# The softmax's row maxima: their multiplication by the unscale moves from VectorE to ScalarE

### Which function is being tuned?

```python
n = x * rsqrt(mean(square(x), -1) + EPS)
h = n * (w * (1.0 + time_emb @ tw.T))[:, None, :]
q, k, v = h @ Wq.T, h @ Wk.T, h @ Wv.T        # rope on q and k
scores = einsum('bkgsd,bktd->bkgst', qg, k) / sqrt(HD)
attn = softmax(scores, axis=-1)
x = res + einsum('bkgst,bktd->bkgsd', attn, v) @ Wo.T
# then a second adaptive norm and x + (silu(h @ Wg.T) * (h @ Wu.T)) @ Wd.T
```

### What was edited?

ScalarE computes `minus_max` for a half, with its scaled copy, directly ahead of the four exponentials of that half. VectorE only reduces. VectorE's next reduction into the same half of `raw_max` now waits for ScalarE's copy of the sequence before (`max_done`), where it waited for the exponentials of the sequence before (`exp_done`).

```diff
             def exps(t, i):
+                half = slice(HH * i, HH * i + HH)
+                wait(act, raw_max_done, 2 * t + i + 1)
+                nc.scalar.activation(minus_max[:, half], raw_max[:, half], ACT.Copy, scale=unscale[:]).then_inc(max_done, 1)
                 wait(act, max_done, 2 * t + i + 1)
                 wait(act, p_turned, 2 * (t - 1) + i + 1)
                 for h in range(HH * i, HH * i + HH):
@@
                 half = slice(HH * i, HH * i + HH)
                 wait(dve, scores_mm, 2 * t + i + 1)
-                wait(dve, exp_done, 2 * (t - 1) + i + 1)
+                wait(dve, max_done, 2 * (t - 1) + i + 1)
                 nc.vector.tensor_reduce(raw_max[:, half], head_bank(t, i).rearrange("p (h t) -> p h t", t=S), AX.X, ALU.max,
                                         negate=True).then_inc(raw_max_done, 1)
-                wait(dve, raw_max_done, 2 * t + i + 1)
-                nc.vector.tensor_scalar(minus_max[:, half], raw_max[:, half], unscale[:], None, ALU.mult).then_inc(max_done, 1)
```

### What did one profiled run look like?

The page is one execution under the profiler, slowest core; times in us unless marked ns, Lnnn a source line. Parts: engine busy times, 40 slices in busy tenths (PEclk is TensorE's granted clock), DMA queues, the critical chain, the costliest instruction groups (busy, mean ns, idle before and its releaser), DMA issues.

```text
span 243.8 us, 6390 instructions
## 1 busy us (share of the span) xinstructions
PE 233.7 (96%) x2266; PEld 220.8 (91%) x2266; DVE 178.6 (73%) x468; ACT 172.7 (71%) x471; POOL 116.6 (48%) x208
## 2 busy tenths in 40 slices
PE   7889876999999999999999999999999999999995
PEld 5777656998999999999999999999999999999995
DVE  5587968779769787679669766979667975883442
ACT  4689887798948786777768784968777873862230
POOL 0316757968831746166523654165525651343240
PEclk9999999999999999999999999999999999999999
DMA  5894452000010000000010001000010001000001
GB/s 187 267 409 157 131 175 87 3 0 4 1 46 0 3 0 16 31 3 1 3 43 3 0 5 44 3 0 3 0 47 0 3 1 46 0 3 18 28 1 43
DMA packets 6415, 11.06 MB, mean 45 GB/s; under 512 B 1136, under 2 KB 2032, under 8 KB 6256
## 3 DMA queue, kind: packets, MB, share of 16 engines
q1 hardware_dynamic: 5952, 10.32, 12.2%
q10 hardware_dynamic: 432, 0.34, 0.5%
HBM read 8.55 MB, written 2.10 MB: 44 GB/s over the span
## 4 chain that ended last, share of the span: by engine, by line
PE 87%; DVE 4%; ACT 2%; POOL 2%; DMA 2%; issue 1%; SPq 0%; DVEq 0%; POOLq 0%; ACTq 0%
PE mlp_ps L717 20%; PE mlp_ps L719 19%; PE mlp_ps L718 19%; PE half_ps L791 5%; PE half_ps L782 3%; PE half_ps L800 3%; PE bank_b L717 2%; PE bank_a L717 2%; PE bank_a L719 2%; PE bank_a L718 2%; PE bank_b L719 2%; PE bank_b L718 2%; DMA tw_sb<-in_tw_dram 2%; PE bank_a L812 1%; PE mlp_ps L835 1%
## 5 line engine op out<-in xcount | busy, mean ns | idle before, releaser
L717 PE MATMUL mlp_ps<-h_hi,wgu_hi 128*128 128x256 f32 x256 | 77.3, 302 | 1.0 <-POOL wgu_lo L339 1.0
L719 PE MATMUL mlp_ps<-h_hi,wgu_lo 128*128 128x256 f32 x256 | 72.0, 281 | 0.0
L718 PE MATMUL mlp_ps<-h_lo,wgu_hi 128*128 128x256 f32 x256 | 71.9, 281 | 0.0
L329 POOL TENSOR_TENSOR m_lo<-wgu_sb,m_hi 128x512 fp32r<-128x512 f32 x31 | 39.9, 1289 | 42.2 <-ACT m_hi L521 42.2
L717 PEld LDWEIGHTS mlp_ps<-h_hi,wgu_hi 128*128 128x128 f32 x256 | 48.1, 188 | 2.4 <-POOL wgu_lo L339 1.2
L718 PEld LDWEIGHTS mlp_ps<-h_lo,wgu_hi 128*128 128x128 f32 x256 | 48.6, 190 | 0.0
L719 PEld LDWEIGHTS mlp_ps<-h_hi,wgu_lo 128*128 128x128 f32 x256 | 48.1, 188 | 0.0
L476 ACT ACTIVATE probs<-half_ps,minus_max,unscale 128x128 f32<-128x128 f32 x120 | 44.4, 467 | 2.5 <-DVE minus_max L1139 2.4
L717 PE MATMUL mlp_ps<-wd_hi,m_hi 128*128 128x256 f32 x128 | 37.1, 290 | 0.0
L719 PE MATMUL mlp_ps<-wd_hi,m_lo 128*128 128x256 f32 x128 | 35.9, 280 | 0.0
L718 PE MATMUL mlp_ps<-wd_lo,m_hi 128*128 128x256 f32 x128 | 35.8, 280 | 0.0
(11 more groups left out here) (152 smaller groups left out, 547.2 us busy)
## 6 DMA issues: line engine op xcount, KB each, us to landing
wgu_sb<-in_wgu_dram SPq DMA_DIRECT2D x2, 1024.0 KB, 8.8
xT_sb<-in_xT_dram SPq DMA_DIRECT2D x7, 256.0 KB, 3.0
x_sb<-in_x_dram SPq DMA_DIRECT2D x7, 256.0 KB, 3.2
out_dram<-x_sb SPq DMA_DIRECT2D x7, 256.0 KB, 2.0
wd_sb<-in_wd_dram SPq DMA_DIRECT2D x1, 1024.0 KB, 11.7
tw_sb<-in_tw_dram SPq DMA_DIRECT2D x2, 256.0 KB, 3.9
wqkv_sb<-in_wqkv_dram ACTq DMA_DIRECT2D x1, 320.0 KB, 3.6
x_sb<-in_x_dram SPq DMA_DIRECT2D x2, 128.0 KB, 3.3
```

The source lines that it names most:

```text
L329: nc.gpsimd.tensor_tensor(m_lo[:, 2 * q:2 * q + 2], act_m[q % 2], m_hi[:, 2 * q:2 * q + 2].bitcast(F32), ALU.subtract).then_inc(m_lo_done, 1)
L717: nc.tensor.matmul(out_ap, a_hi, b_hi, start=first, stop=False)
L718: nc.tensor.matmul(out_ap, a_hi, b_lo, start=False, stop=False)
L719: return nc.tensor.matmul(out_ap, a_lo, b_hi, start=False, stop=last)
```

### How long did it take before?

| | before |
|---|---|
| time, median of 3 runs (lowest to highest) | 245.81 us (245.29 to 245.87) |
| the profiled execution's own time | 245.66 us |
| its span in the trace | 243.8 us |
| granted TensorE clock | 1.00 |
| TensorE busy, share of the span | 233.7 us, 96% |
| VectorE busy | 178.6 us, 73% |
| ScalarE busy | 172.7 us, 71% |
| GpSimd busy | 116.6 us, 48% |
| ScalarE exponentials, 128x128, from half_ps | 120 of 467 ns mean |
| VectorE row maxima, 128x4 from 128x512 | 30 of 685 ns mean |

### What happened to the run time?

Run time went up by 0.54%.

| | before | after |
|---|---|---|
| time, median of 19 runs each (lowest to highest) | 245.70 us (245.19 to 247.15) | 247.09 us (245.87 to 248.42) |
| ratio of after to before, 95% interval | | 1.0054 (1.0039 to 1.0069) |
| span of the profiled execution | 243.8 us | 245.4 us |
| VectorE busy | 178.6 us | 170.2 us |
| ScalarE busy | 172.7 us | 179.4 us |

A forecast was written before the change was run, and what follows sets the result against it. TensorE, running full from 40.38 us on, was taken as the bound, so only the start of the MLP could move. A cost of 1.2 us less a gain of 1.1 us gave +0.1 us: 245.9 us, range 244.8 to 247.0.

The forecast's parts named there:

- the start of the MLP: Ahead of the first MLP matmul at 40.38 us, the only place the change could move: +1.2 - 1.1 = +0.1 us.
- The middle is insulated, nothing is expected at the end of the kernel: Mid-kernel, TensorE busy 59.90 of 60 us, ScalarE and VectorE some 13 us free each: no effect expected at the end.
- ScalarE's chain gets 4 x 0.3 = 1.2 us later for sequences 0 and 1: Attention of sequences 0 and 1, ScalarE never idle: four new copies of 0.3 us each, a cost of 1.2 us.
- VectorE gives back 0.9 to 1.2 us ahead of the first MLP matmul: Second norm's low half starts some 0.9 us earlier without the multiplication; the norm's may slip ahead of GpSimd: 0.9 to 1.2 us.
- It may be slower because the delay reaches the first MLP matmul, 247.0 us: ScalarE's delay arrives in full there, GpSimd's long operation still blocking VectorE: 247.0 us; slower by over 0.3% had chance 0.32.

### Why was the prediction wrong: the start of the MLP was right, the middle had too little slack at one place?

The main cause: in ScalarE's fixed order the copy stands ahead of four exponentials, and behind those, for the second half of each even sequence from 4 on, stands the high half of the MLP's last pair of activations (`m_hi`). GpSimd makes its low half (`m_lo`) from it, and TensorE's down projection takes that. Before the change `m_lo` ended 0.16 us ahead of its matmul, of which 0.06 us are the hand-over. The copy adds 0.32 us, and TensorE loses about 0.3 us at each of six such places. With only these six multiplications moved to ScalarE the kernel took 247.50 us against 245.57 us of the kernel before beside it (ratio 1.0085, 1.0070 to 1.0099); with six spare copies put in there and VectorE multiplying as before, 247.40 us.

- **"The middle is insulated, nothing is expected at the end of the kernel": wrong, and this is the step that failed.** It was read from 59.90 us of TensorE's 60 busy and some 13 us free on ScalarE and VectorE. Busy shares say how much an engine does, not how much later an operation of it may come. The full TensorE was fed just in time: the chain ScalarE `m_hi`, GpSimd `m_lo`, TensorE had 0.16 us of slack against a copy of 0.32 us, and ScalarE's free time lay ahead of it (0.62 us of idle ahead of the scaling of v) and not behind. With the copies of sequences 6, 8, 10, 12 and 14 moved into that idle time, and all 32 still on ScalarE, the kernel took 245.80 us against 245.72 us. The copies of sequences 2 and 3, beside the first MLP matmuls, were not free either: TensorE's lag grew by 0.42 us there, and with ScalarE multiplying for sequences 0 to 3 only it stayed so to the end.
- **"ScalarE's chain gets 4 x 0.3 = 1.2 us later for sequences 0 and 1": right.** A copy took 0.29 to 0.33 us, and TensorE's output projection of sequence 0 started 1.17 us later. The Trainium skill, in "ScalarE: Activation LUTs", What ACT_TABLE_LOAD costs, gives an activation with constant scale and bias as 186 ns + 0.833 ns per element, and 93 ns more for an operand read per partition; by estimate that is 0.28 us for four columns. The trace agrees: 0.286 us was the shortest of the 32.
- **"VectorE gives back 0.9 to 1.2 us ahead of the first MLP matmul": right, a little more came back.** The norm's multiplication started before GpSimd's long subtraction, took 0.34 us in place of 1.43 us, the multiplication of 1.05 us was gone, and the first MLP matmul started 0.13 us earlier than before. As forecast, ScalarE kept it from being more: the low half of the second norm then waited 1.03 us for ScalarE's high half. With ScalarE multiplying for sequences 0 to 3 only, the kernel took 245.97 us, a ratio of 1.0015 (0.9998 to 1.0032).
- **"It may be slower because the delay reaches the first MLP matmul, 247.0 us": the size came true, by another way.** With ScalarE multiplying for sequences 4 to 15 only, where the order of work ahead of that matmul is the old one, the loss was there in full: 246.93 us (1.0060, 1.0036 to 1.0083).
- **What the prediction did not see on the other side:** VectorE's order gained too. The low half of the context (`cT_lo`) stood behind the 0.23 us multiplication, and at sequence 5 ended only 0.05 us ahead of TensorE's output projection; without the multiplication the output projection of sequence 3 regained 0.25 us (at 60.8 us), and those of sequences 5, 7, 9, 11 and 13 regained 0.17 us each. So the whole change cost less (205.1 us from the first MLP matmul to the end) than the six copies alone (205.4 us), although the other 26 also cost TensorE time at sequences 2, 3 and 15.
- The sum from the trace, of TensorE's lag: -0.13 at the first MLP matmul, +0.42 at sequences 2 and 3, -0.25 given back at 60.8 us, +0.58 at the first of the six places, 5 x 0.31 = +1.5 at the others, 5 x -0.18 = -0.9 given back, +0.3 at sequence 15: 1.5 us, the difference of the spans (245.4 - 243.8, rounded, 1.6). Of the 0.58 us, 0.25 us stand there also with the six multiplications back on VectorE, so the copy's own share is 0.33 us, as at the other five. The step at sequence 15 shows only in the traces where ScalarE multiplied for that sequence; it was not tried by itself.

Open: with 26 of the 32 multiplications on ScalarE and those of the six places on VectorE the times of 12 runs fall in two groups, 243.9 to 245.3 and 246.4 to 247.1 us, and their median, 246.51 us, proves nothing by itself. What tells is its trace: 203.4 us from the first MLP matmul to the end, as before the change, and no wait for `m_lo`.

### What carries over to other kernels?

Before work is moved between engines that "have room", take each operation that now stands behind the moved one in the receiving engine's order, follow it to the bounding engine, and subtract: its producer's end from the consumer's start. Here that was 93.06 - 92.90 = 0.16 us, two rows of a timeline, less than the copy's 0.32 us, and it would have shown the place. It would have put the price too low, at 0.16 us: 0.06 us of the slack are the hand-over, and the second matmul behind the stall came 0.10 us late as well, 0.31 us in all. If the place has too little slack, look for the idle time of the same engine nearby: the same copy one step earlier cost TensorE nothing at its five places.

A bounding engine that is "99.8% busy" can still be losing time: the matmul records hid most of the stalls (0.19 us of 60 in busy time, against 0.3 us of stall every 27 us), while the list of waits and the chain of the last end showed them at once.

### What did the runs show of the hardware?

Which VectorE operations GpSimd's long ones stretch. All multiplications of 128x256 by one scalar per partition, before the change and then after it (duration in ns: shortest, median, longest; first and last start):

```profile
L1180 DVE TENSOR_SCALAR x2n<-x_sb,rstd x16: 343/354/1431, 33.5 to 220.2; 128x256 f32<-128x256 f32 x16
```

```profile
L1181 DVE TENSOR_SCALAR x2n<-x_sb,rstd x16: 343/352/355, 34.6 to 221.8; 128x256 f32<-128x256 f32 x16
```

One of 16 met a GpSimd subtraction of 1.27 us and took 1431 ns; in the kernel after, that one had ended before the subtraction began and took 344 ns. The order of starting shows in the small multiplications (128x4) of the kernel before: the one at 38.72 us started 0.26 us behind a subtraction, took 1050 ns and ended 0.02 us after it; five that started 0.11 us ahead of GpSimd's `m_lo`, the first at 86.13 us, took their usual 229 ns. After the change, the reduction at 37.83 us (0.68 us) and the two operations with one input in PSUM at 37.30 us (0.61 us) ran beside the same kind of subtraction at their usual length. The Trainium skill says in "SBUF — State Buffer", Who interferes with whom, that GpSimd and a `tensor_scalar` of VectorE can exclude one another for a whole instruction, that whichever is first goes on, and that reductions are exempt. The trace agrees on the exclusion and on the reductions. On the order it agrees for the small multiplications; the long one of 1431 ns was on record 0.02 us ahead of the subtraction, and was held all the same.

The width of these small ScalarE operations hardly showed: the copy of 128x4 took 0.29 us, the scaling of v, 128x32 from PSUM, 0.29 us too.

In two profiled executions TensorE issued about half as many matmuls between 13 and 17 us as in that of the kernel before. The same matmuls of 320 columns came every 0.27 us there, and every 0.15 us before. The clock row says 1.00 for all of them. In the execution with ScalarE multiplying for sequences 4 to 15, the same matmuls also came every 0.27 us at that time, and there the row (the clock stands third from the end) says 0.50, the lower of TensorE's two levels (1.2 and 2.4 GHz):

```profile
13.00:15.00 2.00, 2.00 (x9) 1.68 (x9) 0.47 (x2) 1.02 (x4) 0.31 (x1) 0.50 1.05 401
```

So the two late starts look like the lower clock, lasting longer; that the rows' 1.00 is wrong for them is inferred from the pace. The traces' own records of the clock begin at 13.0 us before the change and at 17.3 and 17.4 us in these two. Why it lasted longer is open.
